# A ring of 23 slots instead of 22 in a spectral filter on one core

## The chip, the core and the metric

The kernel runs on one core of a Trainium2 chip. Its measure is the device time of one execution in microseconds (us). Before the change it is 1597.37 us, the median of three runs (1596.53 to 1603.1). TensorE multiplies (PE in the profile, its weight loads PEld), VectorE (DVE) and ScalarE (ACT) work elementwise, SyncE (SP) issues the DMAs between the HBM and the on-chip memory SBUF; products land in the accumulators (PSUM, the tile `ps`).

## The reference, cut to what matters

For each of 16 images x of 256 channels x 128 x 128 (float32), project to 16 modes, take the 2D Fourier transform, sum its mean magnitude outside a small radius into 180 angular bins, find up to two peaks, raise the spectrum near the peak angles and lower it elsewhere, transform back, expand to 256 channels, and add to x:

```python
x_proj = jnp.einsum('mc,bchw->bmhw', w_in, x)              # 256 channels -> 16 modes
fs = jnp.fft.fftshift(jnp.fft.fft2(x_proj, norm='ortho'), axes=(-2, -1))
mag_avg = jnp.abs(fs).mean(axis=1)
energy = segment_sum(mag_avg * high_mask, angle_bin, 180)  # per image
es = 0.25 * left + 0.5 * energy + 0.25 * right             # neighbouring bins, zero at the ends
peaks = top_k(where(is_peak, es, -inf), 2)                 # their angles
gain = 1.2 within 15 degrees of a peak, 0.8 elsewhere where high_mask, else 1
x_enh = jnp.fft.ifft2(ifftshift(fs * gain), norm='ortho').real
return x + jnp.einsum('cm,bmhw->bchw', w_out, x_enh)
```

## The kernel before, in words

A batch is one image. Its x is cut into 16 tiles of 8 rows; a tile holds both halves of the channels (k = 0, 1), 1 MB, 8 KB in each partition. The tiles lie in a ring of slots, `x_slots`: tile t of batch b has slot (16 b + t) mod SLOTS, and stays there until the result has been added to it in place and both halves (512 KB each) have been stored. With SLOTS = 22 there are six spare slots (SPARE), so six tiles of the next batch can be loaded before the first sum of this one is stored.

All large DMAs go through SP, in the order of its program. In the step of batch b it issues loads 0 to 5, each as soon as its slot is free; then, from load 6 on, stores of batch b−1 and loads in turn: six stores (FIRST_STORES) ahead of load 6, two more ahead of each later load, up to 2 x 10 = 20 (`due`, L329); load t waits for both stores of tile t−6 of the batch before. The remaining 12 stores follow load 15. Stores go in the order ORDER, which takes the tiles in pairs: (0,k0), (1,k0), (0,k1), (1,k1), (2,k0) and so on; a store waits for the addition with its number.

The engines work in a fixed order too. For a batch b, TensorE runs a *stream*: for s = 0 to 15 it expands step s of the old batch b−1 (two half tiles, L418), turns tile s−1 of the new batch (transpose, L378), and projects tile s (L367), which waits for the tile's load. Before projections 10 to 15 stand 8 to 18 filler products (`keep_warm`, L384). VectorE adds the expanded halves to the slots (L671). ScalarE copies the projected tile to `projected` (L540) and the turned tile into `image` (L550). Then comes what runs on no tile of x, here called the *serial part*: the transform along the rows (L458, into `image`), the one along the columns with the fold matrices (L467), squares and roots of the magnitudes on ScalarE (L583, L590) and VectorE (L689), the mode sums (L478), the sums of bins (L492), the smoothed energies given to all partitions (`gather`, L501), the search for the peaks and the gain (L723 to L766, a chain on VectorE where each step waits for the one before), and the transform back (L511, L400). Projections 0 and 1 of the next batch stand in TensorE's order between L501 and L511. Then the next stream begins.

Squares and roots lie in two alternating buffers in `room`, so the third group's square waits for the first root, and the third and fourth roots (L590) wait until TensorE has summed the first and second groups' modes. The scratch of the peak search has its own ranges of `room`, the energies and the gain their own tiles. The two products of L467 use two matrices that differ in the sign of their lower half. `gather` is a 128 x 128 matrix with 128 equal columns.

Of the kernel before, what the change touches and what calls it, by code (L numbers as in the profile page):

```python
# [17 lines left out]
P = 128  # L18
B, C, H, W = 16, 256, 128, 128
M = 16  # L20
NK = C // P
ROWS = 8
TILES = H // ROWS
SLOTS = 22
SPARE = SLOTS - TILES
# [18 lines left out]
ADDED = {pair: n + 1 for n, pair in enumerate(ORDER)}  # L44
FIRST_STORES = 6

HIGH_RATIO, ALPHA, BETA = 0.3, 1.2, 0.8
# [59 lines left out]
def transform_tables():  # L107
# [17 lines left out]

        "cos_sin_cos_w": np.concatenate([cos[:, :HW_], -sin[:, :HW_], cos[:, :HW_]], axis=1) / P,


        "fold_re": np.concatenate([fold_cos, fold_sin]),
        "fold_im": np.concatenate([fold_cos, -fold_sin]),  # L130

# [7 lines left out]

        "gather": np.zeros((P, P)) + ((n % BAND < PARTS) * (1.0 / M / 4))[:, None],  # L140
    }
# [5 lines left out]
def spectral_filter(nc, x, w_in_t, w_out_t, mats, theta, bins, bin_numbers, reach, out):  # L147
# [7 lines left out]
    with ExitStack() as ctx:  # L155
# [37 lines left out]
        pc = sb("projected", [P, 2 * W])  # L193


        GW = MG * HW_
        room = sb("room", [P, 7 * GW])
        y_sb = [room[:, 512 * s:512 * s + 512] for s in range(2)]
        parts = sb("magnitude_parts", [P, PARTS * HW_ + BAND - PARTS], BF16)
        energy = sb("energy", [P, NBINS + 2])  # L200
        gain = sb("gain", [P, HW_])
        small = sb("small", [P, 4])
# [9 lines left out]

        squares = [room[:, g * 2 * GW:(g + 1) * 2 * GW].rearrange("p (c n) -> p c n", c=2) for g in range(2)]
        roots = [room[:, (4 + g) * GW:(5 + g) * GW] for g in range(2)]
        rest = room[:, 0:HW_]
        es = room[:, 368:550]
        level = room[:, 552:732]
        mask = room[:, 736:916]
        vals = room[:, 920:1100]
        dist = room[:, 1104:1364].rearrange("p (n s k) -> p n s k", n=2, s=2)  # L220
        near = room[:, 1368:1498].rearrange("p (s k) -> p s k", s=2)
        inside = room[:, 1500:1630].rearrange("p (s k) -> p s k", s=2)

# [80 lines left out]
        def _(sp):  # L304
# [17 lines left out]
            def step(b):  # L322
# [4 lines left out]
                for t in range(TILES):  # L327
                    if b.number > 0 and t >= SPARE:
                        due = min(FIRST_STORES + NK * (t - SPARE), NK * (TILES - SPARE))  # L329
                        for n in range(issued, due):  # L330
                            store(b.before(), n)
                        issued = due
                    load(b, t)
                    if b.number == 0 and t == 0:
                        for n in range(2 * BANDS):
                            sp.dma_start(w_out_sb[M * n:M * n + M, n % 2, :], w_out_t).then_inc(tables_in, 16)
                        sp.dma_start(theta_sb[:], theta).then_inc(tables_in, 16)
                        sp.dma_start(bins_sb, bins).then_inc(tables_in, 16)
                        sp.dma_start(numbers_sb, bin_numbers).then_inc(tables_in, 16)
                        sp.dma_start(reach_sb[:], reach).then_inc(tables_in, 16)  # L340
# [13 lines left out]
        def _(pe):  # L354
# [92 lines left out]
            def transform(b):  # L447
# [15 lines left out]
                for g in range(GROUPS):  # L463

                    pe.wait_ge(u_copied, b.at(GROUPS, g + 1))
                    for c, table in enumerate(("fold_re", "fold_im")):
                        mm = nc.tensor.matmul(spec[g][:, c], matrix[table], half_done[:, MG * g:MG * g + MG, c, :],  # L467
                                              start=True, stop=True, skip_group_check=True)
                    mm.then_inc(z_ready, 1)

            def sum_modes(b):
# [3 lines left out]
                for g in range(GROUPS):  # L475
                    pe.wait_ge(rooted, b.at(GROUPS, g + 1))
                    for m in range(MG):
                        mm = nc.tensor.matmul(mag_sums, matrix["ident"], roots[g % 2][:, HW_ * m:HW_ * m + HW_],  # L478
                                              start=(g == 0 and m == 0), stop=(g == GROUPS - 1 and m == MG - 1),
                                              skip_group_check=True)  # L480
                    mm.then_inc(modes_summed, 1)

            def sum_bins(b):
# [15 lines left out]
                pe.wait_ge(energy_copied, b.at(2, 2))  # L499
                for n, shift in enumerate((0, 1, 1, 2)):  # L500
                    mm = nc.tensor.matmul(es_ps, matrix["gather"], energy[:, shift:shift + NBINS],  # L501
                                          start=(n == 0), stop=(n == 3))
                mm.then_inc(bcast_ready, 1)
# [33 lines left out]
        def _(act):  # L537
# [33 lines left out]
            def transform(b):  # L571
# [5 lines left out]
                def square(g):  # L577
                    act.wait_ge(z_ready, b.at(GROUPS, g + 1))
                    for c in (1, 0):
                        if g >= 2 and c == 0:  # L580

                            act.wait_ge(rooted, b.at(GROUPS, g - 1))
                        nc.scalar.activation(squares[g % 2][:, c].rearrange("p (m k) -> p m k", m=MG),  # L583
                                             spec[g][:, c], ACT.Square).then_inc(squared, 1)

                def root(g):
                    act.wait_ge(squares_added, b.at(GROUPS, g + 1))
                    if g >= 2:
# [11 lines left out]
            def copy_energy(b):  # L600

                act.wait_ge(energy_ready, b.at(1, 1))
                n = NBINS // 2
                nc.scalar.copy(energy[:, 1:1 + n], e_bands[:, n:NBINS]).then_inc(energy_copied, 1)
                nc.scalar.copy(energy[:, 1 + n:1 + NBINS], e_bands[:, 0:n]).then_inc(energy_copied, 1)

# [23 lines left out]
        def _(dve):  # L630
            nc.vector.memset(w_in_sb[:], 0.0).then_inc(cleared, 1)
            nc.vector.memset(w_out_sb[:], 0.0).then_inc(cleared, 1)
            nc.vector.memset(parts[:], 0.0).then_inc(vec, 1)
            nc.vector.memset(energy[:], 0.0).then_inc(vec, 1)
            dve.wait_ge(vec, 2)
# [15 lines left out]

            quarter = NBINS // SPARE
            for i in range(SPARE):
                some = slice(quarter * i, quarter * i + quarter)
                nc.vector.tensor_copy(first_bins[:, some], onehot_sb[:, some]).then_inc(slot_free[TILES + i], 16)
# [30 lines left out]
            def transform(b):  # L686
                def add_squares(g):
                    dve.wait_ge(squared, b.at(2 * GROUPS, 2 * g + 2))
                    nc.vector.tensor_tensor(squares[g % 2][:, 0], squares[g % 2][:, 0], squares[g % 2][:, 1],  # L689
                                            ALU.add).then_inc(squares_added, 1)  # L690
# [6 lines left out]
            def direct(b):  # L697
# [21 lines left out]
                for g in range(GROUPS - 2, GROUPS):  # L719
# [5 lines left out]
                link(nc.vector.tensor_tensor_reduce(out=es[:, 1:181], in0=es_ps,  # L725
                                                    in1=energy[:, 0:1].to_broadcast([P, NBINS]), scale=1.0,
                                                    scalar=0.0, op0=ALU.add, op1=ALU.add, accum_out=small[:, 0:1]))
# [18 lines left out]
                link(nc.vector.tensor_tensor(inside, near, reach_sb[:], ALU.is_ge))  # L746
                link(nc.vector.scalar_tensor_tensor(out=gain[:], in0=inside[:, 0], scalar=GAIN_BASE, in1=inside[:, 1],
                                                    op0=ALU.add, op1=ALU.add))
# [54 lines left out]
```

## Time and profile before

| what | value |
|---|---|
| median of three runs | 1597.37 us |
| the profiled execution | 1597.73 us, its span 1596.0 us |
| TensorE busy | 1326.5 us (83%) |
| VectorE busy | 922.4 us (58%) |
| ScalarE busy | 370.2 us (23%) |
| DMA queue of SP | 537.98 MB, 87.2% of 16 engines' span |
| mean DMA rate | 338 GB/s |
| chain that ended last | DMA 42%, PE 37%, DVE 13%, ACT 4% |

The span is the time from the first to the last instruction; the execution's own time is a little longer. A busy TensorE is not one at its peak: products are pipelined, and the fillers count too. The chain is followed back from the last instruction, at each step to what released it.

### The profile page before, as it was taken

Reading aid. Unit: us, or ns where it says so; the run is one execution under the profiler, and the core shown is the slowest. Engines: PE = TensorE matmul, PEld = TensorE weight load, DVE = VectorE, ACT = ScalarE, POOL = GpSimd, SP = SyncE. Lnnn points to the kernel's source line nnn. Section 1 sums busy time; section 2 is a strip of 40 time slices with the busy share of each in tenths; the row PEclk is TensorE's granted clock in tenths of the full one; section 3 lists DMA queues with packets and bytes.
Section 4 is the critical chain, followed back from the end, with each engine's and each line's share of the span. In section 5 each row is a group of like instructions: output and inputs, shape, how many; then the busy total and the mean of one; then the engine's idle time right before and its main releaser. Section 6 shows DMA issues by size and latency. Waiting matters only on the chain.

```text
span 1596.0 us, 30530 instructions
## 1 busy us (share of the span) xinstructions
PE 1326.5 (83%) x13306; PEld 830.7 (52%) x13306; DVE 922.4 (58%) x1493; ACT 370.2 (23%) x897; POOL 0.2 (0%) x4
## 2 busy tenths in 40 slices
PE   5888978888788887978888888887878878798875
PEld 1554636546464563736546464564646546364452
DVE  7265464755656465564655656465564655656457
ACT  1321322213222222322213222222322213222210
POOL 0000000000000000000000000000000000000000
PEclk9999999999999999999999999999999999999997
DMA  9639899797997979899797997979889797997938
GB/s 345 261 119 391 335 364 393 283 390 304 388 392 287 392 278 407 343 348 392 285 390 311 390 389 283 394 289 408 342 340 391 286 391 312 385 389 281 395 121 349
DMA packets 144740, 539.93 MB, mean 338 GB/s; under 512 B 12768, under 2 KB 13408, under 8 KB 144608
## 3 DMA queue, kind: packets, MB, share of 16 engines
q1 hardware_dynamic: 144608, 537.98, 87.2%
q8 instruction: 106, 1.74, 0.4%
q14 instruction: 26, 0.21, 0.0%
HBM read 269.50 MB, written 268.44 MB: 337 GB/s over the span
## 4 chain that ended last, share of the span: by engine, by line
DMA 42%; PE 37%; DVE 13%; ACT 4%; SPq 2%; issue 2%; DVEq 0%
DMA out<-x_slots 33%; DMA x_slots<-in_x 9%; PE ps L418 7%; DVE x_slots L671 5%; PE ps L367 4%; PE ps L511 4%; PE ps L458 4%; PE ps L467 4%; PE ps L478 4%; PE ps L384 4%; PE ps L400 2%; ACT spectrum L611 2%; PE ps L378 2%; PE ps L501 2%; PE ps L492 1%
## 5 line engine op out<-in xcount | busy, mean ns | idle before, releaser
L671 DVE TENSOR_TENSOR x_slots<-ps,x_slots 128x1024 f32<-128x1024 f32 x512 | 603.1, 1220 | 394.6 <-PE ps L418 394.6
L367 PE MATMUL ps<-x_slots,w_in_sb 128*32 128x256 f32 x4096 | 286.9, 399 | 162.3 <-DMA x_slots<-in_x 128.6
L418 PE MATMUL ps<-room,w_out_sb 32*128 32x512 f32 x2048 | 302.9, 661 | 31.5 <-DVE x_slots L671 29.4
L384 PE MATMUL ps<-mats_sb 128*128 128x256 bf16 x2154 | 278.6, 275 | 0.0
L367 PEld LDWEIGHTS ps<-x_slots,w_in_sb 128*32 128x32 f32 x4096 | 113.1, 112 | 273.4 <-DMA x_slots<-in_x 158.3
L540 ACT COPY projected<-ps 128x256 f32<-128x256 f32 x256 | 95.2, 372 | 581.6 <-PE ps L367 581.6
L384 PEld LDWEIGHTS ps<-mats_sb 128*128 128x128 bf16 x2154 | 207.1, 98 | 39.8 <-issue 12.3
L378 PEld LDWEIGHTS ps<-mats_sb,projected 128*128 128x128 f32 x512 | 52.9, 144 | 194.2 <-ACT projected L540 171.5
L418 PEld LDWEIGHTS ps<-room,w_out_sb 32*128 32x128 f32 x2048 | 83.7, 187 | 133.6 <-issue 120.0
L400 PE MATMUL ps<-mats_sb,spectrum 128*128 128x128 f32 x1024 | 139.7, 282 | 14.0 <-ACT spectrum L611 14.0
L400 PEld LDWEIGHTS ps<-mats_sb,spectrum 128*128 128x128 f32 x1024 | 125.1, 194 | 46.5 <-issue 28.1
L378 PE MATMUL ps<-mats_sb,projected 128*128 128x128 f32 x512 | 116.1, 310 | 15.2 <-ACT projected L540 15.2
L511 PE MATMUL ps<-mats_sb,spectrum 128*128 128x128 f32 x512 | 63.6, 284 | 21.7 <-DVE spectrum L766 21.7
L689 DVE TENSOR_TENSOR room<-room 128x260 f32<-128x260 f32 x64 | 27.2, 424 | 93.7 <-ACT room L583 93.7
L550 ACT COPY late_rows<-ps 128x128 f32<-128x128 f32 x128 | 50.2, 393 | 128.5 <-PE ps L378 128.5
L550 ACT COPY image<-ps 128x128 f32<-128x128 f32 x128 | 48.9, 382 | 123.8 <-PE ps L378 123.8
L511 PEld LDWEIGHTS ps<-mats_sb,spectrum 128*128 128x128 f32 x512 | 60.6, 197 | 26.2 <-DVE spectrum L766 19.4
L557 ACT COPY room<-ps 128x512 f32<-128x512 f32 x64 | 37.5, 585 | 149.7 <-PE ps L400 149.7
L458 PE MATMUL ps<-mats_sb,image 128*64 128x130 f32 x1024 | 60.3, 276 | 9.1 <-DVE image L665 9.1
L664 DVE TENSOR_TENSOR image<-image,late_rows 128x128 f32<-128x128 f32 x128 | 36.3, 284 | 54.4 <-ACT late_rows L550 54.4
L458 PEld LDWEIGHTS ps<-mats_sb,image 128*64 128x64 f32 x1024 | 56.4, 137 | 13.6 <-DVE image L665 13.6
L467 PE MATMUL ps<-image,mats_sb 128*128 128x260 f32 x256 | 61.1, 389 | 0.0
(58 smaller groups left out, 692.9 us busy)
## 6 DMA issues: line engine op xcount, KB each, us to landing
x_slots<-in_x SPq DMA_DIRECT2D x256, 1024.0 KB, 11.8
out<-x_slots SPq DMA_DIRECT2D x512, 512.0 KB, 11.0
mats_sb<-in_mats SPq DMA_DIRECT2D x1, 609.5 KB, 4.0
w_out_sb<-in_w_out_t SPq DMA_DIRECT2D x8, 16.0 KB, 5.3
x_slots<-in_bin_numbers SPq DMA_DIRECT2D x1, 90.0 KB, 3.5
theta_sb<-in_theta SPq DMA_DIRECT2D x1, 65.0 KB, 4.1
x_slots<-in_bins SPq DMA_DIRECT2D x1, 65.0 KB, 3.8
reach_sb<-in_reach SPq DMA_DIRECT2D x1, 65.0 KB, 3.6
```

What stands on the lines that cost most here:

```text
L367: mm = nc.tensor.matmul(pj[BAND * j:BAND * j + BAND, :], w_in_sb[:, k, :], xs[:, b.slot(t), k, 2 * W * rows:2 * W * rows + 2 * W], start=( ...
L378: mm = nc.tensor.transpose(tr[:, to, :], pc[:, W * r:W * r + W], matrix["ident"])
L384: nc.tensor.matmul(ps[:, bank, 0:C], idle[:, 0:P], idle, start=True, stop=True, skip_group_check=True)
L400: mm = nc.tensor.matmul(yp[:, i, :], turned_rows[:, sine, half_block, rows, :], table, start=(sine == 0), stop=(sine == 1), skip_group_che ...
L418: mm = nc.tensor.matmul(expanded[n % 3][:, i, :], w_out_sb[rows, e, P * k:P * k + P], y_sb[block % 2][rows, :], start=True, stop=True, til ...
L458: mm = nc.tensor.matmul(half[g][64 * d:64 * d + 64, m // 2, place], xt[:, MG * g + m, 64 * d:64 * d + 64], table, start=True, stop=True, t ...
L467: mm = nc.tensor.matmul(spec[g][:, c], matrix[table], half_done[:, MG * g:MG * g + MG, c, :], start=True, stop=True, skip_group_check=True)
L478: mm = nc.tensor.matmul(mag_sums, matrix["ident"], roots[g % 2][:, HW_ * m:HW_ * m + HW_], start=(g == 0 and m == 0), stop=(g == GROUPS - ...
L511: mm = nc.tensor.matmul(back_h[g][:, m, :], spectrum[:, MG * g + m, 1:1 + P], matrix["back_h"], start=True, stop=True, skip_group_check=True)
L540: nc.scalar.copy(pc[:], pj).then_inc(pc_copied, 1)
L550: nc.scalar.copy(rows, src).then_inc(xt_written, 1)
L671: nc.vector.tensor_tensor(rows, expanded[n % 3], rows, ALU.add).then_inc(added, 1)
```

## The change

The ring gets a 23rd slot, SPARE becomes 7. Other areas shrink or are shared. The squares of the four groups lie in `image`, each group's over its own half transformed values once TensorE has read them, and the roots over the squares, so the three waits named above go. `room` shrinks from 1820 to 1024 columns, and the scratch of the peak search overlaps where a value is no longer needed. The energies lie in the projected tile's area, the gain in `room`. One fold matrix serves both products, with the sign moved into the table of the row transform, and `gather` is one column, broadcast as it is loaded. The smoothing adds two shifted products of 179 columns in place of padded ones of 180. The most stores ahead of the loads are what the last load needs: NEEDED, 19 instead of 20.

```diff
-SLOTS = 22
+SLOTS = 23
 SPARE = SLOTS - TILES
+NEEDED = max(ADDED[t, k] for t in range(TILES - SPARE) for k in range(NK))
-        "cos_sin_cos_w": np.concatenate([cos[:, :HW_], -sin[:, :HW_], cos[:, :HW_]], axis=1) / P,
-        "fold_re": np.concatenate([fold_cos, fold_sin]),
-        "fold_im": np.concatenate([fold_cos, -fold_sin]),
+        "cos_sin_cos_w": np.concatenate([cos[:, :HW_], -sin[:, :HW_], -cos[:, :HW_]], axis=1) / P,
+        "fold": np.concatenate([fold_cos, fold_sin]),
-        "gather": np.zeros((P, P)) + ((n % BAND < PARTS) * (1.0 / M / 4))[:, None],
+        "gather": ((n % BAND < PARTS) * (1.0 / M / 4))[:, None],
+        energy = pc[:, 0:NBINS]
-        room = sb("room", [P, 7 * GW])
+        room = sb("room", [P, 2 * 512])
-        energy = sb("energy", [P, NBINS + 2])
-        gain = sb("gain", [P, HW_])
-        squares = [room[:, g * 2 * GW:(g + 1) * 2 * GW].rearrange("p (c n) -> p c n", c=2) for g in range(2)]
-        roots = [room[:, (4 + g) * GW:(5 + g) * GW] for g in range(2)]
+        squares = [image[:, g * 2 * GW:(g + 1) * 2 * GW].rearrange("p (c n) -> p c n", c=2) for g in range(GROUPS)]
+        roots = [squares[g][:, 0] for g in range(GROUPS)]
...
+        gain = room[:, 528:528 + HW_]
-                        due = min(FIRST_STORES + NK * (t - SPARE), NK * (TILES - SPARE))
+                        due = min(FIRST_STORES + NK * (t - SPARE), NEEDED)
-                for n, shift in enumerate((0, 1, 1, 2)):
-                    mm = nc.tensor.matmul(es_ps, matrix["gather"], energy[:, shift:shift + NBINS],
-                                          start=(n == 0), stop=(n == 3))
+                everywhere = matrix["gather"].to_broadcast([P, P])
+                for n, shift in enumerate((0, 0, 1, -1)):
+                    to = slice(max(shift, 0), NBINS + min(shift, 0))
+                    of = slice(max(-shift, 0), NBINS + min(-shift, 0))
+                    mm = nc.tensor.matmul(es_ps[:, to], everywhere, energy[:, of],
+                                          start=(n == 0), stop=(n == 3), skip_group_check=True)
                 def square(g):
                     act.wait_ge(z_ready, b.at(GROUPS, g + 1))
                     for c in (1, 0):
-                        if g >= 2 and c == 0:
-                            act.wait_ge(rooted, b.at(GROUPS, g - 1))
-                        nc.scalar.activation(squares[g % 2][:, c].rearrange("p (m k) -> p m k", m=MG),
+                        nc.scalar.activation(squares[g][:, c].rearrange("p (m k) -> p m k", m=MG),
                                              spec[g][:, c], ACT.Square).then_inc(squared, 1)
                 def root(g):
                     act.wait_ge(squares_added, b.at(GROUPS, g + 1))
-                    if g >= 2:
-                        act.wait_ge(modes_summed, b.at(GROUPS, g - 1))
-                    nc.scalar.activation(roots[g % 2], squares[g % 2][:, 0], ACT.Sqrt).then_inc(rooted, 1)
+                    nc.scalar.activation(roots[g], squares[g][:, 0], ACT.Sqrt).then_inc(rooted, 1)
```

At the start, VectorE's copy of the first bins' table, which frees the spare slots, goes in seven pieces instead of six.

## Rows read from the trace of the kernel before

**Rows 1.** The chain that ended last, in order of time: start us, us, what.

```profile
168.05 3.77 PE ps L458 x64
...
1512.55 3.77 PE ps L458 x64
```

**Rows 2.** The page's DMA issues: line, queue, operation, count, KB each, us to landing.

```profile
x_slots<-in_x SPq DMA_DIRECT2D x256, 1024.0 KB, 11.8
out<-x_slots SPq DMA_DIRECT2D x512, 512.0 KB, 11.0
```

**Rows 3.** Stretches: from:to, length, busy us per engine, TensorE's clock, DMA share, GB/s.

```profile
568.00:572.00 4.00, 4.00 (x49) 2.18 (x48) 3.63 (x16) 1.05 (x3) 0.00 (x0) 1.00 1.03 408
577.00:585.00 8.00, 7.00 (x59) 5.51 (x57) 2.70 (x3) 2.46 (x3) 0.00 (x0) 1.00 0.01 5
596.00:600.00 4.00, 4.00 (x47) 2.29 (x50) 3.02 (x4) 1.30 (x3) 0.00 (x0) 1.00 0.98 284
604.00:632.00 28.00, 19.44 (x198) 10.21 (x194) 15.73 (x20) 4.78 (x12) 0.00 (x0) 1.00 1.03 417
636.00:640.00 4.00, 3.45 (x37) 1.97 (x38) 1.76 (x5) 0.77 (x2) 0.00 (x0) 1.00 0.98 273
```

**Rows 4.** SP's queue in order of time: start us, us, line, what, count.

```profile
551.64 11.60 SPq L314 DMA_DIRECT2D x_slots<-in_x  x6
585.42 6.54 SPq L320 DMA_DIRECT2D out<-x_slots  x6
592.76 0.39 SPq L314 DMA_DIRECT2D x_slots<-in_x  x1
...
625.11 9.31 SPq L314 DMA_DIRECT2D x_slots<-in_x  x3
634.47 11.54 SPq L320 DMA_DIRECT2D out<-x_slots  x12
```

**Rows 5.** TensorE in order of time, serial part; in brackets its idle time before.

```profile
549.64 1.07 PE L367 MATMUL ps<-x_slots,w_in_sb 128*32 128x256 f32 x16
...
566.56 1.21 PEld L501 LDWEIGHTS ps<-energy,mats_sb 128*128 128x128 f32 x8 [0.31 <-ACT energy L605]
567.98 1.07 PE L367 MATMUL ps<-x_slots,w_in_sb 128*32 128x256 f32 x16
...
574.46 3.84 PE L511 MATMUL ps<-mats_sb,spectrum 128*128 128x128 f32 x32 [1.01 <-DVE spectrum L766]
```

**Rows 6.** TensorE in order of time: projections 7 and 10 to 15 of the stream.

```profile
606.39 1.07 PE L367 MATMUL ps<-x_slots,w_in_sb 128*32 128x256 f32 x16 [1.46 <-DMA x_slots<-in_x]
...
621.62 1.07 PE L367 MATMUL ps<-x_slots,w_in_sb 128*32 128x256 f32 x16 [1.57 <-DMA x_slots<-in_x]
626.89 1.07 PE L367 MATMUL ps<-x_slots,w_in_sb 128*32 128x256 f32 x16 [1.44 <-DMA x_slots<-in_x]
631.55 1.07 PE L367 MATMUL ps<-x_slots,w_in_sb 128*32 128x256 f32 x16 [0.62 <-DMA x_slots<-in_x]
636.55 1.07 PE L367 MATMUL ps<-x_slots,w_in_sb 128*32 128x256 f32 x16 [0.74 <-DMA x_slots<-in_x]
641.12 1.07 PE L367 MATMUL ps<-x_slots,w_in_sb 128*32 128x256 f32 x16
645.53 1.07 PE L367 MATMUL ps<-x_slots,w_in_sb 128*32 128x256 f32 x16
```

**Rows 7.** Who waited for whom: us in total, times, longest us.

```profile
PE ps L367 <- DMA x_slots<-in_x: 128.6, 102, 3.0
...
ACT room L590 <- PE ps L478: 10.8, 31, 0.5
```

**Rows 8.** TensorE's groups by line: count, busy us, mean ns, idle us before.

```profile
L478 PE MATMUL ps<-room,mats_sb 128*128 128x65 f32 x512 | 59.0, 273 | 0.0
```

**Rows 9.** Weight loads by line: count, busy us, mean ns, idle us before.

```profile
L384 PEld LDWEIGHTS ps<-mats_sb 128*128 128x128 bf16 x2154 | 207.1, 98 | 39.8 <-issue 12.3
...
L511 PEld LDWEIGHTS ps<-mats_sb,spectrum 128*128 128x128 f32 x512 | 60.6, 197 | 26.2 <-DVE spectrum L766 19.4 <-issue 6.7
```

More of the change, by code:

```diff
@@ L211, in spectral_filter @@
         turned_rows = turned.rearrange("p (d b i n) -> p d b i n", d=2, b=BLOCKS // 2, i=CHUNK)
-        squares = [room[:, g * 2 * GW:(g + 1) * 2 * GW].rearrange("p (c n) -> p c n", c=2) for g in range(2)]
-        roots = [room[:, (4 + g) * GW:(5 + g) * GW] for g in range(2)]
+        squares = [image[:, g * 2 * GW:(g + 1) * 2 * GW].rearrange("p (c n) -> p c n", c=2) for g in range(GROUPS)]
+        roots = [squares[g][:, 0] for g in range(GROUPS)]
         rest = room[:, 0:HW_]
[L216 to L222, printed above, removed]
+        es = room[:, 68:250]
+        level = room[:, 252:432]
+        mask = room[:, 436:616]
+        vals = room[:, 620:800]
+        dist = room[:, 0:260].rearrange("p (n s k) -> p n s k", n=2, s=2)
+        near = room[:, 264:394].rearrange("p (s k) -> p s k", s=2)
+        inside = room[:, 396:526].rearrange("p (s k) -> p s k", s=2)
+        gain = room[:, 528:528 + HW_]
         ps = ctx.enter_context(nc.psum_tensor("ps", [P, 8, 512], F32))
@@ L465, in transform @@
                     pe.wait_ge(u_copied, b.at(GROUPS, g + 1))
-                    for c, table in enumerate(("fold_re", "fold_im")):
-                        mm = nc.tensor.matmul(spec[g][:, c], matrix[table], half_done[:, MG * g:MG * g + MG, c, :],
+                    for c in range(2):
+                        mm = nc.tensor.matmul(spec[g][:, c], matrix["fold"], half_done[:, MG * g:MG * g + MG, c, :],
                                               start=True, stop=True, skip_group_check=True)
@@ L477, in sum_modes @@
                     for m in range(MG):
-                        mm = nc.tensor.matmul(mag_sums, matrix["ident"], roots[g % 2][:, HW_ * m:HW_ * m + HW_],
+                        mm = nc.tensor.matmul(mag_sums, matrix["ident"], roots[g][:, HW_ * m:HW_ * m + HW_],
                                               start=(g == 0 and m == 0), stop=(g == GROUPS - 1 and m == MG - 1),
@@ L603, in copy_energy @@
                 n = NBINS // 2
-                nc.scalar.copy(energy[:, 1:1 + n], e_bands[:, n:NBINS]).then_inc(energy_copied, 1)
-                nc.scalar.copy(energy[:, 1 + n:1 + NBINS], e_bands[:, 0:n]).then_inc(energy_copied, 1)
+                nc.scalar.copy(energy[:, 0:n], e_bands[:, n:NBINS]).then_inc(energy_copied, 1)
+                nc.scalar.copy(energy[:, n:NBINS], e_bands[:, 0:n]).then_inc(energy_copied, 1)
             def back(b):
@@ L633, in _ @@
             nc.vector.memset(parts[:], 0.0).then_inc(vec, 1)
-            nc.vector.memset(energy[:], 0.0).then_inc(vec, 1)
+            nc.vector.memset(small[:], 0.0).then_inc(vec, 1)
             dve.wait_ge(vec, 2)
@@ L649, in _ @@
             dve.wait_ge(vec, SETUP)
-            quarter = NBINS // SPARE
             for i in range(SPARE):
-                some = slice(quarter * i, quarter * i + quarter)
+                some = slice(NBINS * i // SPARE, NBINS * (i + 1) // SPARE)
                 nc.vector.tensor_copy(first_bins[:, some], onehot_sb[:, some]).then_inc(slot_free[TILES + i], 16)
@@ L688, in add_squares @@
                     dve.wait_ge(squared, b.at(2 * GROUPS, 2 * g + 2))
-                    nc.vector.tensor_tensor(squares[g % 2][:, 0], squares[g % 2][:, 0], squares[g % 2][:, 1],
+                    nc.vector.tensor_tensor(squares[g][:, 0], squares[g][:, 0], squares[g][:, 1],
                                             ALU.add).then_inc(squares_added, 1)
@@ L725, in direct @@
                 link(nc.vector.tensor_tensor_reduce(out=es[:, 1:181], in0=es_ps,
-                                                    in1=energy[:, 0:1].to_broadcast([P, NBINS]), scale=1.0,
+                                                    in1=small[:, 3:4].to_broadcast([P, NBINS]), scale=1.0,
                                                     scalar=0.0, op0=ALU.add, op1=ALU.add, accum_out=small[:, 0:1]))
@@ L746, in direct @@
                 link(nc.vector.tensor_tensor(inside, near, reach_sb[:], ALU.is_ge))
-                link(nc.vector.scalar_tensor_tensor(out=gain[:], in0=inside[:, 0], scalar=GAIN_BASE, in1=inside[:, 1],
+                link(nc.vector.scalar_tensor_tensor(out=gain, in0=inside[:, 0], scalar=GAIN_BASE, in1=inside[:, 1],
                                                     op0=ALU.add, op1=ALU.add))
```

## The prediction, made before the result was known

> **What bounds the kernel now.** I read the views in this order: the chain of waits (what repeats), the stretches (what the DMA engines do), the DMA queue in order of time (what SP issues when), and TensorE in order of time (what each projection waits for).
>
> The chain comes back to the transform's first product 15 times after the first batch, the first at 168.05 and the last at 1512.55 [rows 1]: (1512.55 − 168.05) / 14 = 96.04 us a batch. The 256 loads of 1024 KB and 512 stores of 512 KB [rows 2] make 33.55 MB a batch. The stretches [rows 3] show how they flow: 417 GB/s from 604 to 632, 408 at 568, and 5 GB/s from 577 to 585. So DMA stands still for some 8 us of a batch; elsewhere it is full, with slower places in the flow (284 and 273 GB/s at 596 and 636).
>
> Why it stands still is in the queue's rows [rows 4]. At 551.64 SP issues six loads of the next batch, one per spare slot; the seventh has no free slot until the first sums are stored, and those begin at 585.42. In between lies the serial part of a batch: last projection at 549.64, first store at 585.42, 35.8 us [rows 5, 4]. The queue holds for that part 12 stores (the row at 634.47 shows those of the next serial part) and 6 loads, 12.58 MB, 30.2 us at 417 GB/s. The other ten loads and 20 stores, 20.97 MB, go through in the streaming part, the last three loads together at 625.11.
>
> In the streaming part TensorE follows the loads. Projections 7, 11, 12 and 13 of this batch start when their tile lands, at 606.39, 626.89, 631.55 and 636.55, after 1.46, 1.44, 0.62 and 0.74 us of idling [rows 6]. It is the same in each batch: 102 such waits, 128.6 us in all, 8.6 us for each of 15 streams [rows 7]. So the period is the serial part, whose projections 0 and 1 find their tiles landed, and a stream that DMA paces until near its end.
>
> **The change, part by part.**
>
> *The seventh spare slot.* SP's program in a stream stays the same with one load renamed: six stores, then a load, two stores, a load, and so on. The place at which load 6 stood (592.76, behind the store of tile 0) is now load 7's, which waits for the same tile's store, since seven tiles separate a load from the store that frees its slot. Load t therefore lands where load t−1 did. Load 6 goes with the spare loads into the 8 us gap. At the end of the stream two things go: one load, and the store with n = 19, which NEEDED = 19 now puts behind load 15. That is 1.57 MB less ahead of the last projection, 3.77 us at 417 GB/s.
>
> Now TensorE's side, from [rows 6]. A projection's step without its wait is the distance to the one before less the idle time: 5.27 − 1.44 = 3.83 for 11 (from 621.62), 4.04 for 12, 4.26 for 13, 4.41 for 15 (641.12 to 645.53, where no load was waited for); for 14 I take 4.41 too, as it has the same 18 filler products. With each load one place earlier, load 12 is in at 626.85 and load 13 at 631.51. Projection 12 can start at 626.89, 13 at max(626.89 + 4.26, 631.55) = 631.55. Load 14 has the place of 13 (636.5), less 1.25 us for the store put behind: 14 starts at max(631.55 + 4.41, 635.3) = 635.96. Load 15 has the place of 14 (641.08), less 1.25 at most: 15 starts at max(635.96 + 4.41, 639.9) = 640.4, and if the 1.25 us don't come through, at 641.1. Before it started at 645.53. That is 4.4 to 5.15 us earlier. By bytes alone, had DMA paced the end of the stream before, it would be 3.77; it is more because before the last projection came 4.41 us of TensorE's own steps after load 14, and now load 14 is early. I take 4.9 us for each of the 15 streams that load (the 16th only stores): 73.5 us.
>
> *What this takes from the cover.* The serial part now has 13 stores and 7 loads over it, 14.16 MB, 33.9 us at 417 GB/s, in a part of 35.8: the idle 8 us shrink to 2 or 3. Load 0 of the next batch lands behind 13 stores, 7.86 MB or 18.9 us after load 15; projection 0 is wanted at 567.98 − 549.64 = 18.3 us after projection 15 [rows 5], which itself starts about 0.5 us after load 15 lands. So it arrives about when it is wanted. Behind it TensorE still idles 1.01 us before the inverse transform [rows 5], so up to 1 us of lateness costs nothing; beyond it each us costs 15 us in all. I take nothing, and keep 1 us a batch (15 us) for the range.
>
> *Squares and roots in the image.* Three waits on ScalarE go. Two of them (the root's, for the mode sums) cost it 10.8 us in the run, 0.35 each [rows 7], but TensorE's mode sums, which follow, have 0.0 us of idle before them in all 512 products [rows 8]: they are bound by their own pace, and a root that comes earlier only waits longer. Bounds: nothing, and a gain of 0.35 us a batch if the last root were late. I take nothing.
>
> *Scratch over itself, energies in the projected tile's area, gain in the room.* The instructions stay in number, shape and order, and each link of that chain already waited for the one before, so overlapping areas add no wait. The energies' area is next written by ScalarE's copy of projection 0, which TensorE runs after the energies are read. Nothing, in both directions.
>
> *One fold matrix, gather as a broadcast column.* As many products and weight loads as before. Reading a weight by one column repeated is not in this trace. The eight loads of that line take 1.21 us, 151 ns each, and lie on the chain [rows 5]. The costliest full load in a row here is 197 ns, the cheapest 98 [rows 9]; by these the edit costs between −0.4 and +0.4 us a batch, −7 to +6 us in all. I take nothing, being nearest to the line's own row. The table is 255 columns (127 KB) smaller, 0.3 us once at the start, and the setup has one small copy more, under the first loads: −0.3 us together.
>
> Sum, against the profiled execution: 1597.73 (span 1596.0, 1.73 around it) − 73.5 − 0.3 = 1523.9. The median of the runs is 0.36 us lower, so 1524.
>
> One rule speaks against this. The Trainium skill, "DMA: Bandwidth & Descriptors", section "Bandwidth", says that between HBM and SBUF the HBM side binds at about 358 GB/s a core; by that 33.55 MB take an estimated 93.7 us, the 96.04 us can shrink by 2.3 at most, and the kernel ends near 1563. The 28 us at 417 GB/s, loads and stores mixed [rows 3], contradict it as a ceiling on this core running alone.
>
> **The rivals.**
>
> *A: only the bytes are saved.* If the store put behind load 15 is no gain and the slow place at the end of the stream (273 GB/s at 636) moves behind load 14, the stream is shorter by what the bytes say, 3.0 to 3.8 us: 45 to 57 us, 1541 to 1552. For it: the slow place at 636 [rows 3] lies just where loads 14 and 15 run; against it: loads and stores behind it keep their order, so it should move forward with them.
>
> *B: the flow has a sustained limit.* The idle gap may be what lets the rest run at 417 GB/s; filled, the slow places (284 at 596, 273 at 636) grow and take back half of it. The gain falls to 2.3 us a batch: 1563. The same comes out when loads 0 and 1 arrive over 3 us late. Against it: 417 GB/s hold from 604 to 632, through 28 us [rows 3]. The rule of the Trainium skill named above would give the same time.
>
> *C: slower.* The repeated weight column reads slowly. The place is the four products between the energies' copy and the peak search, 8 loads, all on the chain. From 0.61 us more per load (4.9 / 8), which makes a load of 0.76 us, five times the present, it eats the gain; at 0.9 more, 7.2 us in each of 16 batches, the kernel ends at 1524 + 115 = 1639. Nothing in the rows goes beyond 0.2 us.
>
> *D: nothing is gained.* Were the streams bound by TensorE, an earlier load would not help: 1597. The 8.6 us of waits per stream [rows 7] speak against it.
>
> **How the numbers follow.** Forecast (4.2 to 5.3 us a batch, 1517 to 1535) 0.72; a little better, through the faster weights or fewer slow places, 0.05; A 0.10; B 0.07; D 0.02; C 0.04. The range reaches from 1510 (5.3 us a batch and 7 us of weights) to 1550, which takes in nearly all of A. About 0.5% (8 us) is what a measurement can tell from no change here: faster 0.94, same 0.02, slower 0.04.
>
> **What would show it.** In the profile after: a period near 91 us; seven loads in one row of the queue before the first store; 2 to 3 us without DMA instead of 8; projections 7 to 10 without waits for loads, the total of these waits well under 128.6 us, the last one starting about 55 us after the first store instead of 60; the serial part still 35.8 us. Wrong would be: a serial part that waits for loads 0 or 1, weight loads of the gather line over 0.2 us, or stretches in mid-stream below 400 GB/s.

## The result and the profile after

The changed kernel takes 1524.06 us (median of 4 runs, 1519.26 to 1528.67); the kernel before took 1598.51 us in the runs beside it (1596.53 to 1603.1). The ratio is 0.953, 95% interval 0.9494 to 0.9567. The profiled execution took 1524.51 us, its span is 1522.7 us; the span before was 1596.0, so 73.3 us are to be explained.

The chain of waits of the changed kernel, start us, us, what; L460 is the line that was L458 [rows 1]. Below it is the same product of the second batch, from TensorE in order of time, since the chain does not pass through it:

```profile
709.51 3.77 PE ps L460 x64
...
1438.40 3.77 PE ps L460 x64
```

```profile
164.25 3.77 PE L460 MATMUL ps<-mats_sb,image 128*64 128x130 f32 x64 [0.57 <-DVE image L664]
```

Eight batches lie between the first two: (1438.40 − 709.51) / 8 = 91.11 us a batch. Over the same 14 batches as in [rows 1] it is (1438.40 − 164.25) / 14 = 91.01 us, 5.03 less than 96.04, which makes 70.4 us. The second transform comes 3.8 us earlier (164.25 against 168.05), and what follows the last one is 0.9 us longer (84.3 against 83.5); together that is the 73.3 us.

SP's queue in order of time (start us, us, line, what, count), one serial part and the stream behind it:

```profile
618.25 15.75 SPq L316 DMA_DIRECT2D x_slots<-in_x  x7
...
651.61 6.54 SPq L322 DMA_DIRECT2D out<-x_slots  x6
658.19 1.34 SPq L316 DMA_DIRECT2D x_slots<-in_x  x1
...
689.37 0.65 SPq L322 DMA_DIRECT2D out<-x_slots  x1
690.16 9.08 SPq L316 DMA_DIRECT2D x_slots<-in_x  x2
699.29 11.79 SPq L322 DMA_DIRECT2D out<-x_slots  x13
```

Seven loads now go before the first store, and 13 stores follow load 15 (against 6 and 12 in [rows 4]). The two loads at 690.16 are 14 and 15; nearly all of the 9.08 us is SP waiting for the store n = 18 to land before it issues load 15.

Stretches of the changed kernel (from:to, length, busy us of PE, PEld, DVE, ACT, POOL, TensorE's clock, DMA share, GB/s):

```profile
638.00:642.00 4.00, 4.00 (x42) 2.87 (x35) 3.83 (x11) 0.76 (x2) 0.00 (x0) 1.00 1.03 415
647.00:651.00 4.00, 3.87 (x33) 2.78 (x32) 0.64 (x1) 0.59 (x1) 0.00 (x0) 1.00 0.42 170
651.61:659.61 8.00, 6.62 (x66) 3.11 (x66) 7.46 (x7) 1.34 (x3) 0.00 (x0) 1.00 0.91 361
659.61:663.61 4.00, 4.00 (x46) 2.19 (x42) 3.07 (x3) 1.03 (x3) 0.00 (x0) 1.00 0.95 199
664.00:692.00 28.00, 24.48 (x246) 12.88 (x242) 19.83 (x22) 6.89 (x17) 0.00 (x0) 1.00 1.02 414
697.61:703.61 6.00, 5.98 (x68) 3.37 (x68) 2.76 (x4) 1.14 (x3) 0.00 (x0) 1.00 0.83 231
```

Where [rows 3] had 8 us at 5 GB/s, 4 us before the first store now run at 170 on average. In the 13 inner batches of the trace the time below 20 GB/s, counted in quarters of a microsecond, was 7.0 to 9.0 us each before and is 2.0 to 3.5 now, about as the prediction had it. Mid-stream is as before, 414 GB/s against 417. The two low places are still there, 8 us after the first store and at the end of the stream.

TensorE of the changed kernel in order of time, in brackets the idle time before: projection 15 of one batch, the energies' weight loads, projections 0 and 1 of the next, the transform back, then projections 10, 13, 14 and 15:

```profile
615.84 1.07 PE L369 MATMUL ps<-x_slots,w_in_sb 128*32 128x256 f32 x16 [0.17 <-DMA x_slots<-in_x]
632.75 1.21 PEld L506 LDWEIGHTS ps<-projected,mats_sb 128*128 128x128 f32 x8 [0.30 <-ACT projected L605]
634.91 1.07 PE L369 MATMUL ps<-x_slots,w_in_sb 128*32 128x256 f32 x16 [0.67 <-DMA x_slots<-in_x]
637.84 1.07 PE L369 MATMUL ps<-x_slots,w_in_sb 128*32 128x256 f32 x16 [0.29 <-DMA x_slots<-in_x]
640.65 3.84 PE L516 MATMUL ps<-mats_sb,spectrum 128*128 128x128 f32 x32
...
682.74 1.07 PE L369 MATMUL ps<-x_slots,w_in_sb 128*32 128x256 f32 x16 [1.01 <-DMA x_slots<-in_x]
...
697.63 1.07 PE L369 MATMUL ps<-x_slots,w_in_sb 128*32 128x256 f32 x16 [0.73 <-DMA x_slots<-in_x]
702.04 1.07 PE L369 MATMUL ps<-x_slots,w_in_sb 128*32 128x256 f32 x16
706.50 1.07 PE L369 MATMUL ps<-x_slots,w_in_sb 128*32 128x256 f32 x16
```

From the first store at 651.61 to projection 15 at 706.50 are 54.89 us; in [rows 4, 6] it was 645.53 − 585.42 = 60.11. Over all 15 streams of each trace the mean is 55.16 against 60.29. From projection 15 at 615.84 to the first store at 651.61 are 35.77 us, as in [rows 4, 5]; the mean over 15 is 35.86 against 35.79. Projection 0 now waits 0.67 us for its tile and comes 19.07 us after projection 15 instead of 18.34, and the 1.01 us of idling before the transform back are used up.

Waits and groups over the whole run (the forms of [rows 7 to 9]; the wait of L590 for the mode sums is gone from the list):

```profile
PE ps L369 <- DMA x_slots<-in_x: 75.3, 83, 1.9
...
L480 PE MATMUL ps<-image,mats_sb 128*128 128x65 f32 x512 | 58.9, 273 | 0.0
L506 PEld LDWEIGHTS ps<-projected,mats_sb 128*128 128x128 f32 x128 | 19.4, 189 | 4.9 <-ACT projected L605 4.9
```

### The profile page after: what moved, and what is told of

It is laid out like the page before. It is cut to its first block, busy times and chain, and to the rows that moved or that the text cites. A ratio compares the mean times of both kernels' runs of the same rounds, so it can differ in the third digit from the quotient of the medians.

```text
span 1522.7 us, 30499 instructions
## 1 busy us (share of the span) xinstructions
PE 1312.7 (86%) x13306; PEld 828.0 (54%) x13306; DVE 922.3 (61%) x1494; ACT 368.8 (24%) x897; POOL 0.2 (0%) x4
## 4 chain that ended last, share of the span: by engine, by line
DMA 41%; PE 41%; DVE 11%; ACT 4%; issue 2%; SPq 1%; DVEq 0%
DMA x_slots<-in_x 22%; DMA out<-x_slots 19%; PE ps L420 12%; PE ps L369 9%; DVE x_slots L670 8%; PE ps L402 5%; PE ps L516 4%; PE ps L386 3%; PE ps L380 3%; ACT spectrum L611 2%; PE ps L460 1%; PE ps L469 1%; PE ps L480 1%; ACT image L555 1%; ACT room L562 1%
## 5 line engine op out<-in xcount | busy, mean ns | idle before, releaser
L369 PE MATMUL ps<-x_slots,w_in_sb 128*32 128x256 f32 x4096 | 284.3, 396 | 117.2 <-DMA x_slots<-in_x 75.3
L420 PE MATMUL ps<-room,w_out_sb 32*128 32x512 f32 x2048 | 299.1, 653 | 31.2 <-DVE x_slots L670 29.1
L688 DVE TENSOR_TENSOR image<-image 128x260 f32<-128x260 f32 x64 | 27.2, 425 | 93.7 <-ACT image L585 93.7
L460 PE MATMUL ps<-mats_sb,image 128*64 128x130 f32 x1024 | 60.3, 276 | 9.1 <-DVE image L664 9.1
L460 PEld LDWEIGHTS ps<-mats_sb,image 128*64 128x64 f32 x1024 | 56.4, 137 | 13.6 <-DVE image L664 13.6
```

The source lines that it names most:

```text
L369: mm = nc.tensor.matmul(pj[BAND * j:BAND * j + BAND, :], w_in_sb[:, k, :], xs[:, b.slot(t), k, 2 * W * rows:2 * W * rows + 2 * W], start=( ...
L420: mm = nc.tensor.matmul(expanded[n % 3][:, i, :], w_out_sb[rows, e, P * k:P * k + P], y_sb[block % 2][rows, :], start=True, stop=True, til ...
L460: mm = nc.tensor.matmul(half[g][64 * d:64 * d + 64, m // 2, place], xt[:, MG * g + m, 64 * d:64 * d + 64], table, start=True, stop=True, t ...
```

## The experiments

Each kernel differs from the changed one by the lines shown. "Stream" is the time from a batch's first store to the last projection, as in the section above; a period is worked out from the transforms of the second and the last batch, 14 batches apart. Means are over the 15 streams of a trace.

**Does the ring alone give the gain?** Two kernels with the other edits kept, and the ring at 22 and at 21.

```diff
-SLOTS = 23
+SLOTS = 22
```

> All edits of the change but the ring, which stays at 22 slots (SPARE 6, and NEEDED works out as 20, the old cap). Theory (the seventh spare slot gives all of the gain, the other edits cost and give nothing): the time of the kernel before within 0.4%, 1591 to 1604 us, period 96.0 us, stream from first store to projection 15 60.3 us, serial part 35.8 us. Rival (the squares' waits, the smaller table or the other edits carry part of it): at least 1 us a batch of it stays, 1582 us or less. Rival (the broadcast weight column costs time that the ring's gain hid): 1605 us or more.

Measured: 1596.12 us, ratio 0.9988 (0.9973 to 1.0004). The chain of this kernel:

```profile
168.34 3.77 PE ps L460 x64
...
1508.31 3.77 PE ps L460 x64
```

Its period is (1508.31 − 168.34) / 14 = 95.71 us against 96.04. So the squares in the image, the shared areas, the single fold matrix and the broadcast weight column together are worth nothing that can be measured (the interval reaches from 4.3 us less to 0.6 us more). Both rivals fall.

```diff
-SLOTS = 23
+SLOTS = 21
```

> The changed kernel with 21 slots (SPARE 5, NEEDED 23). Theory (a stream is as long as the loads and stores ahead of its last load): 11 loads and 23 stores go before the last projection instead of 10 and 20 with 22 slots, 2.62 MB more, 6.3 us at 417 GB/s; projection 15 starts 5 to 6 us later after the first store (about 65.5 us instead of 60.3), the serial part stays 35.8 us: 1597 + 15 x 5.2 = 1675, 1660 to 1690 us. Rival (the step from 22 to 23 was worth so much only because it just fitted the gap): half of that or less, under 1640 us.

Measured: 1673.18 us, ratio 1.0461 (1.0429 to 1.0492); the theory's 1675 holds. The chain, then the queue in order of time:

```profile
174.09 3.77 PE ps L460 x64
...
1586.70 3.77 PE ps L460 x64
```

```profile
574.57 11.31 SPq L316 DMA_DIRECT2D x_slots<-in_x  x5
609.75 6.54 SPq L322 DMA_DIRECT2D out<-x_slots  x6
```

The period is 100.90 us. From 21 to 22 slots it falls by 5.2 us, from 22 to 23 by 4.7 (91.01): each of these two spare loads is worth about the same. Whether a 24th slot would still be, with 2.0 to 3.5 us of the gap left, was not run.

**Is it the gap, or the load's freedom from waiting?** The seventh spare load is held back to the first store of the stream.

```diff
-                    load(b, t)
+                    if b.number == 0 or t != SPARE - 1:
+                        load(b, t)
...
                             store(b.before(), n)
+                            if n == 0:
+                                load(b, SPARE - 1)
```

> The changed kernel with the seventh spare load held back until the first store of the stream is issued (it is the same slot, but its transfer leaves the serial part and lies behind the first store). Theory on the gain (the seventh load helps by using the gap before the stream): most of the gain goes, since the stream then carries nine loads and one more, 10 loads in all: loads 7 to 15 land 2.5 us later less what a fuller queue gives back; 1535 to 1565 us. Rival (what helps is that the load waits for no store, wherever its bytes are moved, because low places in the flow come from a nearly empty queue): the low place 8 to 12 us after the first store (158 GB/s) goes and pays for it, 1515 to 1530 us.

Measured: 1563.88 us, ratio 0.9794 (0.9764 to 0.9825). Of the 72.1 us between 22 and 23 slots 39.8 are lost, 2.7 a batch, one load's 2.5 us and a little; the other 32.2 us stay. The queue and two stretches of this kernel:

```profile
669.61 0.36 SPq L322 DMA_DIRECT2D out<-x_slots  x1
670.01 0.43 SPq L316 DMA_DIRECT2D x_slots<-in_x  x1
670.74 5.41 SPq L322 DMA_DIRECT2D out<-x_slots  x5
```

```profile
669.61:677.61 8.00, 6.62 (x66) 3.11 (x66) 7.46 (x7) 1.33 (x3) 0.00 (x0) 1.00 0.87 266
677.61:681.61 4.00, 4.00 (x46) 2.18 (x42) 3.07 (x3) 1.03 (x3) 0.00 (x0) 1.00 1.03 413
```

The low place did not go, it moved to the held load: 266 GB/s in the first 8 us where the changed kernel has 361, and 413 in the 4 us that had 199. So the load's bytes in the gap are a little over half of the gain (by the period, 94.01 us here, nearly two thirds). The rest is in the order of the queue: with 23 slots each of loads 7 to 13 stands behind two stores fewer than with 22, load 7 for example behind six and not eight, and that holds in this kernel too. Two stores are 2.5 us at 417 GB/s; the mean of projection 13 is 51.03 us after the first store with 22 slots, 49.33 here and 46.27 in the changed kernel. No run takes the two stores away alone, but the run with seven first stores below puts one store more ahead of these loads, and its period is longer by as much as that store's bytes take. The first low place comes with the first load among the stores.

**The store behind load 15.** The prediction gave it up to 1.25 us. First it is put back ahead of loads 14 and 15, then two stores are put between these loads.

```diff
-                        due = min(FIRST_STORES + NK * (t - SPARE), NEEDED)
+                        due = min(FIRST_STORES + NK * (t - SPARE), NEEDED + 1)
```

> The changed kernel with 20 stores ahead of the loads instead of 19 (the store n = 19 again ahead of loads 14 and 15). Theory, as the prediction sized it (a store put behind load 15 brings loads 14 and 15 up to 1.25 us forward): projection 14 and 15 0.4 to 0.8 us later, 1530 to 1537 us. Rival (in the trace of the changed kernel the queue runs low while SP waits for the store n = 18, 0.37 of full at 699 us, and only slow packets follow; a store more in the queue keeps it going): load 15 lands no later, 1510 to 1525 us, and the low stretch is gone.

Measured: 1527.77 us, ratio 0.9565 (0.9536 to 0.9595), between the two forecasts, 3.7 us more than the changed kernel and not clear of it. Its period is 91.36. Projections 14 and 15 of the same batch as above, whose first store is at 651.18:

```profile
702.34 1.07 PE L369 MATMUL ps<-x_slots,w_in_sb 128*32 128x256 f32 x16 [0.37 <-DMA x_slots<-in_x]
...
706.75 1.07 PE L369 MATMUL ps<-x_slots,w_in_sb 128*32 128x256 f32 x16
```

Load 14 now lands 51.15 us after the first store in the mean, against 50.06, and projection 14 starts as it lands in all 15 streams, where in the changed kernel it came 0.6 us behind it. Projection 15 follows at 55.60 against 55.16. That is the theory's working at the low end of its size; 1.5 us of it come back because loads 0 and 1, behind one store fewer, are in time again.

```diff
-                        due = min(FIRST_STORES + NK * (t - SPARE), NEEDED)
+                        due = min(FIRST_STORES + NK * (t - SPARE), NEEDED + (2 if t == TILES - 1 else 0))
```

> The changed kernel with two stores (n = 19 and 20) put between loads 14 and 15. Theory (at the end of the stream SP waits 9 us for the store n = 18 to land while only one load is queued behind it, the flow sinks to 153 GB/s 48 us after the first store, and that low place, not the bytes, sets when load 15 lands): the low place becomes shallower (over 250 GB/s), load 15 lands at the same time within 0.5 us, 1517 to 1528 us. Rival (every store ahead of load 15 delays it by its bytes, as the prediction had it): load 15 2.5 us later, projection 15 2 us later, 1548 to 1556 us.

Measured: 1522.84 us, ratio 0.9538 (0.9509 to 0.9566). The stretch from 46 to 52 us after the first store, first with the one store ahead, then with the two between (0.83 of full and 231 GB/s in the changed kernel):

```profile
697.18:703.18 6.00, 5.32 (x60) 3.05 (x60) 2.86 (x5) 0.76 (x2) 0.00 (x0) 1.00 0.98 302
```

```profile
694.44:700.44 6.00, 5.77 (x64) 3.37 (x68) 2.96 (x5) 0.98 (x3) 0.00 (x0) 1.00 1.02 406
```

The second low place goes when stores are queued behind load 14: it is the queue running low while SP waits for n = 18. The 1.05 MB of two more stores would be 2.5 us at 417 GB/s; load 15 lands 0.5 us later in the mean (55.13 us after the first store against 54.61), and projection 15 hardly so (55.19 against 55.16). So the bytes between loads 14 and 15 count for a fifth of their size; the rest fits into SP's wait.

**Loads 0 and 1 of the next batch.** They are issued behind n = 27 and n = 29 of the tail.

```diff
+EARLY = {27: 0, 29: 1}
...
-                    load(b, t)
+                    if b.number < 2 or t not in EARLY.values():
+                        load(b, t)
...
                         store(b.before(), n)
+                        if n in EARLY and b.number < B - 1:
+                            load(Batch(b.number + 1), EARLY[n])
```

> The changed kernel with loads 0 and 1 of the next batch issued among the last stores (behind n = 27 and n = 29) instead of behind all of them. Theory (their lateness is nearly covered by the 1 us that TensorE had to spare): they land 4 us or more before they are wanted, projection 0 starts 18.3 us after projection 15 again (now 18.4 to 19.5), the serial part 35.76 instead of 35.86 us; gain 0.1 us a batch, 1519 to 1525 us. Rival (lateness of loads 0 and 1 costs fully, 0.9 us a batch): 1508 to 1513 us.

Measured: 1518.33 us, ratio 0.9505 (0.9475 to 0.9535), a little under the theory's range. TensorE of this kernel, projections 15, 0 and 1 and the transform back:

```profile
704.38 1.07 PE L374 MATMUL ps<-x_slots,w_in_sb 128*32 128x256 f32 x16
...
722.71 1.07 PE L374 MATMUL ps<-x_slots,w_in_sb 128*32 128x256 f32 x16
725.30 1.07 PE L374 MATMUL ps<-x_slots,w_in_sb 128*32 128x256 f32 x16
...
729.19 3.84 PE L521 MATMUL ps<-mats_sb,spectrum 128*128 128x128 f32 x32 [1.01 <-DVE spectrum L770]
```

Projection 0 comes 18.33 us after projection 15 again and the 1.01 us are back. The gain is 5.7 us in the medians, with intervals that overlap. The serial part, where the lateness would cost, fell from 35.86 to 35.77 us in the mean, 1.4 us over the run: nearly covered, as the prediction had it. The rest is not told from scatter.

**The fillers.** 8 instead of 18 before projections 14 and 15.

```diff
-WARM_BEFORE = {10: 8, 11: 12, 12: 14, 13: 16, 14: 18, 15: 18}
+WARM_BEFORE = {10: 8, 11: 12, 12: 14, 13: 16, 14: 8, 15: 8}
```

> The changed kernel with 8 filler products instead of 18 before projections 14 and 15 (1.2 us less TensorE time each). Theory (after the change both TensorE and DMA are near their limit at the end of a stream: projection 14 starts 0.7 us after its load landed, projection 15 0.5 us on average, and loads 0 and 1 of the next batch land just when they are wanted): projection 15 up to 0.5 us earlier, projections 0 and 1 not earlier, so 1516 to 1525 us. Rival (TensorE's own steps bound the end of the stream): 1.2 to 2.4 us a batch less, 1488 to 1506 us.

Measured: 1521.73 us, ratio 0.9545 (0.95 to 0.959): no gain that can be told, as the theory had it. Projection 15 comes 0.5 us earlier in the mean (54.65 against 55.16) and now starts as load 15 lands, in all 15 streams; the serial part is 0.75 us longer (36.61 against 35.86). About half of that is slow transforms; the other half comes with loads 0 and 1, for which projection 0 waits 0.99 us instead of 0.73. TensorE of this kernel, projection 15 and the transform of one batch, and the clock there:

```profile
246.47 1.07 PE L369 MATMUL ps<-x_slots,w_in_sb 128*32 128x256 f32 x16 [2.03 <-DMA x_slots<-in_x]
249.73 6.08 PE L460 MATMUL ps<-mats_sb,image 128*64 128x130 f32 x64
```

```profile
247.70:254.50 6.80, 6.31 (x50) 5.65 (x52) 0.49 (x2) 1.85 (x4) 0.00 (x0) 0.50 1.02 416
```

Here TensorE idled 2.03 us for load 15; then its clock was granted at 0.50, the lower level of 1.2 GHz, and the transform took 6.08 us instead of 3.77. Four of the 16 transforms took 4.99 to 6.08 us, 7.4 us more in all; in the changed kernel, with 18 fillers, all took 3.77. The fillers cost TensorE time, and where the load is late the transform keeps its clock with the long ones. Whether by their work or because TensorE then idles less, no run separates.

**A faster version.** What the runs above say is put together: n = 18 earlier, so that SP need not wait behind load 14 (FIRST_STORES = 7), loads 0 and 1 in the tail, fewer fillers. First the single step, then the sum of them (loads 0 and 1 by the same lines as above), then the same with still fewer fillers, and a way with six first stores and the store n = 19 between loads 14 and 15.

```diff
-FIRST_STORES = 6
+FIRST_STORES = 7
```

> The changed kernel with seven stores instead of six ahead of the first load of a stream, and nothing else, so that n = 18 stands ahead of load 13 and loads 13, 14 and 15 follow each other. Theory (bytes ahead of a load set when it lands, as long as the queue is full; TensorE's steps do the rest): loads 8 to 13 land 1.25 us later, projection 13 too, and projections 14 and 15 follow it by 4.41 us each, whatever load 15 does: 0.9 to 1.3 us a batch slower, 1535 to 1545 us, with the low place at the end of the stream gone. Rival (the low place at the end costs what it looks like, 2.8 us a batch): faster, 1490 to 1515 us.

Measured: 1540.21 us, ratio 0.9625 (0.9606 to 0.9645), as the theory had it: alone the step costs 16 us, 1.26 a batch (period 92.27). One store's bytes more stand ahead of loads 7 to 13, projection 13 comes 1.41 us later in the mean, and TensorE's steps follow. Load 15 has as many bytes ahead of it as in the changed kernel and lands 1.4 us earlier (53.24 against 54.61), since SP no longer waits for n = 18 between the last two loads.

```diff
+EARLY = {27: 0, 29: 1}
...
-FIRST_STORES = 6
+FIRST_STORES = 7
-WARM_BEFORE = {10: 8, 11: 12, 12: 14, 13: 16, 14: 18, 15: 18}
+WARM_BEFORE = {10: 8, 11: 12, 12: 14, 13: 16, 14: 10, 15: 10}
```

> An attempt at a faster version: the changed kernel with seven stores ahead of the first load of a stream instead of six (so n = 18 goes ahead of load 13, and SP need not wait for it behind load 14), 10 fillers instead of 18 before projections 14 and 15, and loads 0 and 1 among the last stores. Theory (low place gone at the end, TensorE's steps shortened, loads 0 and 1 in time): projection 15 at 53.5 to 54.5 us after the first store, serial part 35.8, 1500 to 1513 us. Rival (each load one store later costs 1.25 us and the clock falls in the transform with fewer fillers): 1520 us or more.

Measured: 1509.32 us, ratio 0.9451 (0.9423 to 0.9478).

```diff
-WARM_BEFORE = {10: 8, 11: 12, 12: 14, 13: 16, 14: 10, 15: 10}
+WARM_BEFORE = {10: 8, 11: 12, 12: 14, 13: 16, 14: 6, 15: 5}
```

> The faster version (seven stores first, loads 0 and 1 among the last stores) with 6 and 5 fillers before projections 14 and 15 instead of 10. Theory (projection 15 starts 1.1 us after its load there, bound by TensorE's steps): up to 1 us a batch less, 1495 to 1505 us. Rival (with fewer products the clock falls to half in the transform now and then, 2.3 us each time): 1508 us or more.

Measured: 1498.12 us, ratio 0.9373 (0.9336 to 0.941), the fastest version. Its projections 13, 14 and 15:

```profile
687.54 1.07 PE L374 MATMUL ps<-x_slots,w_in_sb 128*32 128x256 f32 x16 [0.72 <-DMA x_slots<-in_x]
690.64 1.07 PE L374 MATMUL ps<-x_slots,w_in_sb 128*32 128x256 f32 x16
693.72 1.07 PE L374 MATMUL ps<-x_slots,w_in_sb 128*32 128x256 f32 x16
```

The steps to 14 and 15 are 3.10 and 3.08 us instead of 4.41 and 4.46, and no load is late behind them, so fewer fillers pay here where they did not in the run above.

```diff
+EARLY = {27: 0, 29: 1}
...
-                        due = min(FIRST_STORES + NK * (t - SPARE), NEEDED)
+                        due = min(FIRST_STORES + NK * (t - SPARE), NEEDED + (t == TILES - 1))
-WARM_BEFORE = {10: 8, 11: 12, 12: 14, 13: 16, 14: 18, 15: 18}
+WARM_BEFORE = {10: 8, 11: 12, 12: 14, 13: 16, 14: 10, 15: 10}
```

> The faster version another way: six stores first as in the changed kernel, one store (n = 19) between loads 14 and 15, 10 fillers before projections 14 and 15, loads 0 and 1 among the last stores. Theory (projection 13 1.25 us earlier than with seven stores first, but load 15 waits for n = 18, which lands late): projection 15 bound by load 15, 54.6 to 55.2 us after the first store, 1511 to 1520 us. Rival (the end of the stream is TensorE's): 1495 to 1505 us.

Measured: 1524.43 us, ratio 0.953 (0.9505 to 0.9555), slower than its theory. Load 15 bounds the stream as it said (projection 15 at 55.17 in the mean), and five of the 16 transforms are slow again, 5.7 us in all, more than the 4.4 us by which it missed the theory's 1520; projection 15 and the transform of one batch:

```profile
430.78 1.07 PE L374 MATMUL ps<-x_slots,w_in_sb 128*32 128x256 f32 x16 [1.92 <-DMA x_slots<-in_x]
433.79 4.89 PE L465 MATMUL ps<-mats_sb,image 128*64 128x130 f32 x64 [0.21 <-DVE image L669]
```

Six stores first leave SP waiting for n = 18, and with the short fillers TensorE idles 1.0 to 2.0 us before projection 15.

## Why the prediction was right

- **The seventh spare load: right.** 4.9 us a batch were forecast for 15 streams; the mean stream fell by 5.13 us (60.29 to 55.16), the period by 5.03, and 22 slots with all other edits gave the old time. That each load took the place of the one before shows at projection 13: 46.13 us after the first store was forecast (631.55 − 585.42), 46.02 measured. It is more than one load's bytes: loads 7 to 13 also moved ahead of two stores, as the run with the load held back shows. Rival A (1541 to 1552) counted the bytes ahead of load 15 alone, which was too little: before the change projection 15 waited for its load in none of the 15 streams, so TensorE's steps after load 14 had bound the end.
- **The store behind load 15: right for load 14, right in size but not in its reason for load 15.** Load 14 was to come 1.25 us before the place of 13; with the store put back it lands 1.1 us later, at that place (51.15 us after the first store, 51.12 for load 13 before). Load 15 was to take the place of 14, less 1.25 us at most, and lands 1.1 us before that place (54.61 against 55.74). But it is SP's wait that sets this more than bytes: 2.5 us of stores between loads 14 and 15 moved it by 0.5. The sum does not hang on it, since it let TensorE's steps bind the end: 50.54 and 54.98 us were forecast for projections 14 and 15 of this batch, 50.43 and 54.89 measured, and projection 15 waited for its load in 3 of 15 streams, 0.11 to 0.44 us.
- **The cover: right.** The serial part stayed 35.77 us; loads 0 and 1 came 0.7 us late, which the 1.01 us of idling took. Issuing them earlier gave 5.7 us at most, of the 15 kept for the range, and 1.4 of it in the serial part.
- **The edits costed at nothing: right.** The eight loads of the repeated column take 1.21 us, the same as [rows 5]; rival C falls. The mode sums still have 0.0 us of idle before them. (The diff takes four waits out of ScalarE's program, not three: the fourth group's square waited for the second root.)
- **The ceiling (rival B): wrong for this core.** Mid-stream ran at 414 GB/s with the gap filled, and the 33.55 MB of a batch in 91.01 us are 369 GB/s over a whole period. The Trainium skill's "DMA: Bandwidth & Descriptors", section "Bandwidth", gives about 358 GB/s as a core's share when both cores of an HBM domain stream. This trace runs above that; every run here used one core.
- **The sum came closer than its terms, which is in part luck.** It gave 1523.9 us, and the profiled execution took 1524.51. The streams gave 77.0 us where 73.5 were counted; 1.1 of it went in the serial parts, 1.7 before the first transform and 0.9 behind the last. The four runs lie between 1519.26 and 1528.67.
- **Two small misses.** 0.3 us were to be gained at the start; the first transform came 1.66 us later instead (71.44 before, 73.10 after), but in the experiments with the same fillers it lies anywhere from 70.77 to 73.22, so this is scatter. And projection 10 still waited (1.01 us), where waits up to it were to go. It starts 31.13 us after the first store, where projection 9 stood before (31.24): its load took the place of the one before, and TensorE was there early. In total the waits fell from 128.6 to 75.3 us.

## What to carry to other kernels

Where one resource stands still because another part of the loop holds its buffers, a buffer more is worth the transfer that then fits into the gap, and the stores that the loads behind it no longer stand behind; here these were a good third of the gain or more. What the rest of the loop gains can be read by giving each transfer the landing time of the one before it. Work out next what is late then: here three things (SP's in-order wait, the fillers, the first loads of the next batch) lay close to the new end. None of them alone gave an interval clear of the changed kernel's, and together they gave 25.9 us (1498.12 against 1524.06); which pairs would do was not run. Filling the queue behind SP's wait brought no time by itself (1522.84); it did no harm either.

## What the runs showed that was not expected

- Where the queue runs low the rate falls further than the busy share of the DMA engines: the 6 us around the end of SP's wait ran at 231 GB/s with DMA 0.83 busy, and at 406 with two stores behind load 14. The kernel's time was the same in both. The other low place, 4 us at 199 GB/s where 414 would do, an estimated 2.1 us a batch, comes with the first load among the stores and moves with it; why it comes is not shown.
- The slot's gain has two parts, the load in the gap and the two stores that it lets each of the next loads pass. The prediction gave each load the place of the one before and so had both without naming the second.
- The number of fillers before the last two projections can be too small (the clock at 0.50 for 6.8 us after 2.03 us of idling, with 8) and too large (steps of 4.41 us with 18, 3.1 with 6 and 5). Which it is depends on when the last load lands.
